# A fused attention and FP4 feed-forward kernel on one core: one loop's instruction order replaced by another on all five engines

### Which function is being tuned?

```python
x = x + tanh(g_xattn) * attention(layernorm(x), ctx, ctx)   # 16 heads of 16, softmax, W_q W_k W_v W_o with biases
x = x + tanh(g_ffn) * ffn(layernorm(x))                     # FP4 in blocks of 16, hidden width 704
# ffn: xq = fp4(x); h = silu(xq @ fp4(w_gate).T) * (xq @ fp4(w_up).T); return fp4(h) @ fp4(w_down).T
```

### Which lines change?

The parts themselves, their tiles and their sizes stay. Their order in the loops of SyncE, GpSimd, ScalarE, VectorE and TensorE is a new one, and RING follows TensorE's. The new iteration starts at `hidden_T 1`, so the parts that stood at the end of the old iteration have a lag larger by one. TensorE's order, with the lag in brackets, before:

scores 1 (4), gate_up 2 (7), xn_T (2), gate_up 3 (7), context_T (2), values 0 (5), scores_T 4 (5), gate_up 4 (7), scores 2 (4), down 0 (9), scores_T 5 (5), down 1 (9), scores_T 6 (5), max_T 0 (4), gate_up 5 (7), hidden_T 0 (8), scores_T 7 (5), queries (2), heads_T 0 (5), values 1 (5), keys (2), heads_T 1 (5), xq_T (6), hidden_T 1 (8), scores 3 (4), scores_T 0 (4), hidden_T 2 (8), v_product (2), scores_T 1 (4), attn_T (5), gate_up 0 (6), max_T 1 (4), scores 0 (3), scores_T 2 (4), gate_up 1 (6), output_product (5), scores_T 3 (4)

and after:

hidden_T 1 (9), v_product (3), attn_T (6), scores_T 1 (5), scores 0 (4), hidden_T 2 (9), gate_up 0 (7), max_T 1 (5), scores_T 2 (5), gate_up 1 (7), output_product (6), gate_up 2 (7), scores 1 (4), scores_T 3 (5), context_T (2), gate_up 3 (7), values 0 (5), scores 2 (4), scores_T 4 (5), xn_T (2), gate_up 4 (7), down 0 (9), scores_T 5 (5), heads_T 0 (5), down 1 (9), scores_T 6 (5), max_T 0 (4), queries (2), scores_T 7 (5), gate_up 5 (7), values 1 (5), hidden_T 0 (8), keys (2), heads_T 1 (5), scores 3 (4), xq_T (6), scores_T 0 (4)

The diff, cut to the ring, SyncE's loop and the first half of TensorE's loop; GpSimd's, ScalarE's and VectorE's loops are reordered in the same manner:

```diff
@@ -220,27 +220,27 @@
             return g if 0 <= g < GROUPS else None
 
 
-        RING = [(7, gu_read, 4, 2),
+        RING = [(9, hqT_lo, 4, 2),
+                (3, v_ready, 1, 1),
+                (6, aT_lo, 1, 1),
+                (9, hqT_lo, 4, 4),
+                (7, gu_read, 4, 1),
+                (7, gu_act, 8, 2),
+                (6, x1_ready, 1, 1),
+                (7, gu_read, 4, 2),
+                (2, cT_lo, 1, 1),
+                (7, gu_read, 4, 3),
                 (2, xnT_lo, 1, 1),
-                (7, gu_read, 4, 3),
-                (2, cT_lo, 1, 1),
                 (7, gu_act, 8, 6),
                 (9, o_ready, 1, 1),
+                (5, attn_ready, 2, 1),
+                (2, qf_ready, 4, 4),
                 (7, gu_read, 4, 4),
                 (8, hqT_lo, 4, 1),
-                (2, qf_ready, 4, 4),
-                (5, attn_ready, 2, 1),
                 (2, kf_ready, 4, 4),
                 (5, attn_ready, 2, 2),
-                (6, xqT_lo, 1, 1),
-                (8, hqT_lo, 4, 2),
-                (8, hqT_lo, 4, 4),
-                (2, v_ready, 1, 1),
-                (5, aT_lo, 1, 1),
-                (6, gu_read, 4, 1),
-                (6, gu_act, 8, 2),
-                (5, x1_ready, 1, 1)]
-        GU2, XNT, GU3, CT, GU4, DN, GU5, HT0, QP, OT0, KP, OT1, XQT, HT1, HT2, VP, AT, GU0, GU1, OP = range(20)
+                (6, xqT_lo, 1, 1)]
+        HT1, VP, AT, HT2, GU0, GU1, OP, GU2, CT, GU3, XNT, GU4, DN, OT0, QP, GU5, HT0, KP, OT1, XQT = range(20)
...
 
             for it in range(ITERS):
-                if (g := group(it, 5)) is not None:
-                    load_residual(g)
+                if (g := group(it, 3)) is not None:
+                    load_ops(g)
                 if (g := group(it, 0)) is not None:
                     load_x(g)
+                if (g := group(it, 9)) is not None:
+                    store(g)
                 if (g := group(it, 2)) is not None:
                     send_q(g, 0)
+                if (g := group(it, 5)) is not None:
+                    load_residual(g)
                 if (g := group(it, 2)) is not None:
                     send_k(g, 0)
...
@@ -1080,80 +1080,80 @@
                 transposes(xn2, XQT).then_inc(xqT_ps, 1)
 
             for it in range(ITERS):
+                if (g := group(it, 9)) is not None:
+                    hidden_T(g, 1, it)
+                if (g := group(it, 3)) is not None:
+                    v_product(g, it)
+                if (g := group(it, 6)) is not None:
+                    attn_T(g, it)
+                if (g := group(it, 5)) is not None:
+                    scores_T(g, 1)
+                if (g := group(it, 4)) is not None:
+                    scores(g, 0)
+                if (g := group(it, 9)) is not None:
+                    hidden_T(g, 2, it)
+                if (g := group(it, 7)) is not None:
+                    gate_up(g, 0, it)
+                if (g := group(it, 5)) is not None:
+                    max_T(g, 1)
+                if (g := group(it, 5)) is not None:
+                    scores_T(g, 2)
+                if (g := group(it, 7)) is not None:
+                    gate_up(g, 1, it)
+                if (g := group(it, 6)) is not None:
+                    output_product(g, it)
+                if (g := group(it, 7)) is not None:
+                    gate_up(g, 2, it)
                 if (g := group(it, 4)) is not None:
                     scores(g, 1)
-                if (g := group(it, 7)) is not None:
-                    gate_up(g, 2, it)
-                if (g := group(it, 2)) is not None:
-                    xn_T(g, it)
+                if (g := group(it, 5)) is not None:
+                    scores_T(g, 3)
+                if (g := group(it, 2)) is not None:
+                    context_T(g, it)
                 if (g := group(it, 7)) is not None:
                     gate_up(g, 3, it)
-                if (g := group(it, 2)) is not None:
-                    context_T(g, it)
                 if (g := group(it, 5)) is not None:
                     values(g, 0)
-                if (g := group(it, 5)) is not None:
-                    scores_T(g, 4)
-                if (g := group(it, 7)) is not None:
-                    gate_up(g, 4, it)
                 if (g := group(it, 4)) is not None:
                     scores(g, 2)
+                if (g := group(it, 5)) is not None:
+                    scores_T(g, 4)
+                if (g := group(it, 2)) is not None:
+                    xn_T(g, it)
+                if (g := group(it, 7)) is not None:
+                    gate_up(g, 4, it)
                 if (g := group(it, 9)) is not None:
                     down(g, 0, it)
...
```

More of the change, by code:

```diff
@@ L384, in _ @@
             for it in range(ITERS):
+                if (g := group(it, 3)) is not None:
+                    load_ops(g)
+                if (g := group(it, 0)) is not None:
+                    load_x(g)
+                if (g := group(it, 9)) is not None:
+                    store(g)
+                if (g := group(it, 2)) is not None:
+                    send_q(g, 0)
                 if (g := group(it, 5)) is not None:
                     load_residual(g)
-                if (g := group(it, 0)) is not None:
-                    load_x(g)
-                if (g := group(it, 2)) is not None:
-                    send_q(g, 0)
                 if (g := group(it, 2)) is not None:
@@ L402, in _ @@
                     load_c(g)
-                if (g := group(it, 2)) is not None:
-                    load_ops(g)
-                if (g := group(it, 8)) is not None:
-                    store(g)
             for r in range(X1_BUFS):
@@ L494, in _ @@
             for it in range(ITERS):
+                if (g := group(it, 7)) is not None:
+                    product_C(g, 0)
+                if (g := group(it, 6)) is not None:
+                    scale_of_squares(g, squares2, var_e2, neg2, rstd2, shift2, ln2, ln2_scale, xn2_ready)
                 if (g := group(it, 4)) is not None:
@@ L500, in _ @@
                     product_A(g, 1)
+                if (g := group(it, 1)) is not None:
+                    scale_and_shift(g, ln1, ln1_scale, mv, var_e, neg, rstd, shift, xn_ready)
                 if (g := group(it, 7)) is not None:
                     product_C(g, 1)
-                if (g := group(it, 1)) is not None:
-                    scale_and_shift(g, ln1, ln1_scale, mv, var_e, neg, rstd, shift, xn_ready)
                 if (g := group(it, 2)) is not None:
                     split_1(qf, qparts, q_split, g, qf_ready)
-                if (g := group(it, 7)) is not None:
-                    block_scale(qh, hq_steps, g)
                 if (g := group(it, 2)) is not None:
@@ L514, in _ @@
                     split_2(qf, qparts, q_split, g)
+                if (g := group(it, 7)) is not None:
+                    block_scale(qh, hq_steps, g)
                 if (g := group(it, 5)) is not None:
@@ L522, in _ @@
                     minus_mean(g, sum2, neg2, ln2, ln2_scale)
-                if (g := group(it, 6)) is not None:
-                    product_C(g, 0)
-                if (g := group(it, 5)) is not None:
-                    scale_of_squares(g, squares2, var_e2, neg2, rstd2, shift2, ln2, ln2_scale, xn2_ready)
         @block.scalar
@@ L634, in _ @@
             for it in range(ITERS):
+                if (g := group(it, 8)) is not None:
+                    up_A(g, 1)
+                if (g := group(it, 6)) is not None:
+                    exponential(g, 6)
+                if (g := group(it, 5)) is not None:
+                    take_mT(g, 0)
+                if (g := group(it, 6)) is not None:
+                    exponential(g, 7)
+                if (g := group(it, 3)) is not None:
+                    project(QP, qf, qparts, bq_t, 0.25, q_ps, q_split, q_out, qf_ready, g)
@@ new lines, in _ @@
+                if (g := group(it, 8)) is not None:
+                    gate_up_C(g, 1)
+                if (g := group(it, 6)) is not None:
+                    take_oT(g, 1)
+                if (g := group(it, 9)) is not None:
+                    hidden_high(g, 0)
+                if (g := group(it, 3)) is not None:
+                    project(KP, kf, kparts, bk_t, 1.0, k_ps, k_split, k_out, kf_ready, g)
+                if (g := group(it, 7)) is not None:
+                    high(xqT[0][:], XQT, xqT_ps, g + 1, gu_ps, 6 * g, xqT_hi)
@@ new lines, in _ @@
+                if (g := group(it, 5)) is not None:
+                    exponential(g, 0)
+                if (g := group(it, 9)) is not None:
+                    hidden_high(g, 1)
+                if (g := group(it, 3)) is not None:
+                    second_part(qf, qparts, q_split, g)
+                if (g := group(it, 3)) is not None:
+                    second_part(kf, kparts, k_split, g)
+                if (g := group(it, 3)) is not None:
+                    take_v(g)
```

(167 more changed lines are left out.)

### Where does the old version spend its time?

How to read it: one execution, slowest core, us unless ns; L and a number is a source line. 1 busy time by engine, 2 the same in 40 slices (tenths; PEclk the granted TensorE clock), 3 DMA queues, 4 the chain that set the end, 5 groups by cost and what they waited for, 6 DMA issues and landing times.

```text
span 1937.5 us, 50315 instructions
## 1 busy us (share of the span) xinstructions
PE 1835.5 (95%) x18232; PEld 1662.3 (86%) x18232; DVE 1757.9 (91%) x2862; ACT 1365.1 (70%) x3349; POOL 1265.9 (65%) x1741
## 2 busy tenths in 40 slices
PE   1579999999999999999999999999999999999987
PEld 1568899999999999999999999989999999999876
DVE  6347999999999999999999999999999999999987
ACT  0457777777777777777777777777777777777652
POOL 2236776767676677767676767777677767676531
PEclk6679999999999999999999999999999999999998
DMA  2476556555654655566555545655655556455300
GB/s 91 96 144 139 115 120 133 124 115 129 127 127 113 134 123 126 116 137 123 119 123 129 124 114 133 127 124 115 134 124 122 119 126 134 116 125 117 67 24 22
DMA packets 206470, 226.32 MB, mean 117 GB/s; under 512 B 27280, under 2 KB 193680, under 8 KB 193936
## 3 DMA queue, kind: packets, MB, share of 16 engines
q1 hardware_dynamic: 199696, 221.53, 52.0%
q10 hardware_dynamic: 6528, 1.57, 0.4%
HBM read 154.34 MB, written 67.11 MB: 114 GB/s over the span
## 4 chain that ended last, share of the span: by engine, by line
PE 90%; DVE 5%; DMA 2%; ACT 1%; issue 1%; SPq 1%; POOL 0%; ACTq 0%; POOLq 0%; DVEq 0%
PE ring L916 56%; PE pv_bank L999 6%; PE st_bank L983 6%; PE s_bank L1011 6%; PE ring L938 6%; PE ring L1031 4%; PE ring L966 3%; PE ring L956 2%; DMA qs<-mT 1%; DVE qh_amax L718 1%; DMA ks<-k_scr 0%; DVE h L724 0%; PE pv_bank L973 0%; DVE h L737 0%; DMA gf<-in_g_ffn_dram 0%
## 5 line engine op out<-in xcount | busy, mean ns | idle before, releaser
L916 PE MATMUL ring<-wguT,xqT 128*128 128x512 f32 (+1 forms) x2304 | 587.6, 391 | 0.9 <-DVE hqT L741 0.7
L626 ACT ACTIVATE pr<-st_bank 128x512 f32<-128x512 f32 x512 | 308.2, 602 | 238.7 <-PE st_bank L983 181.9
L916 PEld LDWEIGHTS ring<-wguT,xqT 128*128 128x128 f32 x2304 | 400.5, 190 | 51.1 <-DVE xqT L741 1.1
L799 DVE TENSOR_REDUCE mneg<-s_bank 128x8 f32<-128x1024 f32 x256 | 309.2, 1208 | 59.6 <-PE s_bank L1011 59.4
L916 PE MATMUL ring<-wdT,hqT 128*128 128x256 f32 x1920 | 253.5, 284 | 0.0
L479 POOL TENSOR_TENSOR h<-u,yh 128x512 f32<-128x512 f32 x128 | 165.0, 1289 | 122.6 <-DVE u L778 107.4
L483 POOL TENSOR_TENSOR h<-u,yh 128x192 f32<-128x192 f32 x128 | 96.9, 757 | 225.9 <-DVE u L783 225.8
L916 PEld LDWEIGHTS ring<-wdT,hqT 128*128 128x128 f32 x1920 | 242.3, 191 | 0.0
L983 PE MATMUL st_bank<-qs,ks 99*128 99x128 bf16 x2048 | 203.3, 222 | 14.8 <-ACT pr L626 9.2
L1011 PE MATMUL s_bank<-ks,qs 96*128 96x128 bf16 x2048 | 159.5, 221 | 8.8 <-DMA ks<-k_scr 7.5
L983 PEld LDWEIGHTS st_bank<-qs,ks 99*128 99x128 bf16 x2048 | 127.1, 98 | 42.1 <-issue 13.0
(11 more groups left out here) (140 smaller groups left out, 4549.9 us busy)
## 6 DMA issues: line engine op xcount, KB each, us to landing
ks<-k_scr SPq DMA_DIRECT2D x384, 128.0 KB, 7.5
q_scr<-qparts SPq DMA_DIRECT2D x384, 64.0 KB
k_scr<-kparts SPq DMA_DIRECT2D x384, 64.0 KB
qs<-q_scr SPq DMA_DIRECT2D x64, 384.0 KB, 5.1
x_in<-in_x_dram SPq DMA_DIRECT2D x64, 256.0 KB, 3.3
c_in<-in_ctx_dram SPq DMA_DIRECT2D x64, 256.0 KB, 3.2
qs<-q_scr SPq DMA_DIRECT2D x64, 256.0 KB, 5.8
x<-in_x_dram SPq DMA_DIRECT2D x64, 256.0 KB, 2.7
```

What stands on the lines that cost most here:

```text
L626: nc.scalar.activation(pr[:, n % PR_BUFS], st_bank[:].rearrange("p (h t) -> p h t", h=4), ACT.Exp).then_inc(p_ready, 1)
L799: dve.tensor_reduce(mneg[:, b, 8 * (i % 2):8 * (i % 2) + 8], s_bank[:].rearrange("p j (h t) -> p (j h) t", t=SEQ), AX.X, ALU.max, negate=T ...
L916: ins = pe.matmul(dst, lhs[a][k], rhs[b][k], start=(first and k == 0 and i == 0), stop=(k == n - 1 and i == 2))
```

### How long did it take before?

| what | value |
|---|---|
| time, median of 3 runs (lowest to highest) | 1940.56 us (1940.05 to 1940.70) |
| profiled execution: its own time / span in the trace | 1939.32 us / 1937.5 us |
| busy: TensorE matmul, VectorE, ScalarE, GpSimd | 1835.5, 1757.9, 1365.1, 1265.9 us |
| busy in the 300 us from 900 to 1200 us: the same four | 300.00, 287.18, 227.03, 214.70 us |
| busy in the first 60 us: the same four | 11.85, 39.13, 10.15, 15.83 us |
| TensorE's share of the chain that ended last | 90% |
| mean granted clock of TensorE, as a share of full speed | 0.971 |

### Faster or slower?

Faster: a run takes 1.1% less time than it did.

The changed kernel took 1918.45 us (median of four runs, 1915.60 to 1921.90), against 1940.3 us for the kernel before, timed beside it. The ratio is 0.9889, with a 95% interval from 0.9872 to 0.9906: 1.1% faster, or 22 us. The forecast was 1923.5 us.

What follows compares the result with a forecast made beforehand. TensorE was taken as the limit at 27.98 us an iteration, VectorE close behind. Handoff terms of 0.24 and 0.20 us were taken as 0.30 us, over 64 iterations 19 us, less 2 us for waits: 1923.5 us, range 1901 to 1951 us.

Steps and rivals of the forecast that it cites:

- TensorE is the limit of every iteration: Steady state: TensorE busy in all 300 us, 27.98 us an iteration; VectorE close behind with 1.2 us of slack.
- turned blocks hand over 0.08 us sooner to a split product than to a scores block: TensorE: 0.35 us against 0.43 us, six such handoffs per iteration instead of three, 0.24 us saved.
- values, moved away from behind turned blocks, saves 0.20 us more: TensorE: values twice behind gate_up instead of turned blocks, two handoffs at 0.10 us, 0.20 us an iteration.
- late start: Values behind gate_up on TensorE: the 0.20 us may stay there instead of being saved; the forecast had no row.
- The sum of 0.30 us an iteration: TensorE: net gain taken from the 0.24 and 0.20 us terms; over 64 iterations 19 us.
- the two terms' sum of 0.44 us: TensorE handoffs per iteration: 0.24 us for turned blocks into split products and 0.20 us for values.
- 64 iterations and 2 us for waits: Whole kernel: 0.30 us over 64 iterations makes 19 us, less 2 us for small waits at the new places.
- filling and emptying hardly change: Pipeline start and end, with setup: expected to hardly change, so no time was counted for them.
- the distance from xn_T to down 0 stays at about seven iterations: Pipeline depth: the reason given for setup, filling and emptying hardly changing.
- the ring or VectorE comes late once per iteration: TensorE waits for a ring bank or split part: 0.6 us net makes 38 us, 1979 us; slower had chance 0.22.

Runs made afterwards that it cites:

- The four variants with the old lags: Kernel before with TensorE reordered: values moved, 0.9977; five moves, 1.0140; those with scores 2 put back, 1.0002; those with one VectorE pair swapped, 0.9961.
- the two with the new lags: Changed kernel, TensorE alone: five pairs of neighbours swapped back, ratio 0.9986; scores 1 and scores 2 put back between split products, ratio 0.9946.
- five moves: Kernel before, TensorE's order alone: both values moves, and scores_T 7, down 0 and gate_up 2 moved ahead of neighbours; 1963.96 us, ratio 1.0140.
- one variant: Kernel before with TensorE's order alone changed, then scores 2 put back ahead of down 0; 1937.66 us, ratio 1.0002.

### Why was the prediction right?

The main cause of the measured 22 us is the order of blocks on TensorE: an iteration of the steady state takes 27.67 us instead of 27.98 us with the same instructions, and over 56 iterations that makes 17.3 us of the 20.8 us by which the profiled span fell. Runs that changed TensorE's order alone show 0.20 of these 0.31 us. In the kernel before, moving values (32 matmuls with 32-column weights) from behind turned blocks (four 128x128 transposes) to behind split products took 0.07 us off, at 0.9977 of the time of the kernel before. In the changed kernel, putting two scores blocks back between split products cost 0.13 us and brought the ratio from 0.9889 to 0.9946 (1927 us). Swapping five pairs of neighbours there, so that a scores block and not a turned block stands ahead of the product, cost 0.22 us (ratio 0.9986, 1934 us). The change itself adds only three such handoffs, two of them by the moves of values; the third is worth about 0.04 us, an estimate from the five swaps.

Some 0.05 us of the rest is a wait for VectorE that the kernel before had in every iteration and the changed kernel has not. It stood between attn_T and gate_up 0. The kernel before, TensorE and VectorE, one fence each, and then VectorE in the changed kernel:

```profile
1015.15 0.60 PE L938 MATMUL ring<-ident,attn 128*128 128x128 f32 x4
1015.57 1.64 PE L916 MATMUL ring<-wguT,xqT 128*128 128x512 f32 x6
```

```profile
1014.75 0.68 DVE L741 TENSOR_TENSOR hqT<-ring,hqT 128x512 fp32r<-128x512 f32 x1
```

```profile
1000.00 0.68 DVE L741 TENSOR_TENSOR hqT<-ring,hqT 128x512 fp32r<-128x512 f32 x1
```

gate_up 0 writes the bank of hidden_T 1, which VectorE reads for the low part until 1015.43 us. gate_up 0 starts 0.146 or 0.147 us after the end of that read in each of the 52 whole iterations from 300 to 1800 us, and its first matmul comes 0.09 us after the last turned one, where the other turned blocks of either kernel hand over to a product after 0.03 us. In the changed kernel the same read ends 0.71 us ahead of gate_up 0, and the handoff takes 0.03 us. So part of the gain does come from a shorter wait for another engine. That the new order on VectorE gives it is argued from these rows: no run changed that order alone. The parts add up to 0.29 of the 0.31 us (0.07, 0.13, 0.04 and 0.05 us).

- The forecast said that TensorE is the limit of every iteration. That held: in the three runs just named an iteration came within 0.05 us of what the handoffs on TensorE were expected to sum to. But that TensorE is busy in all of the 300 us from 900 to 1200 us in both kernels does not show it, since the wait of 0.06 us leaves no idle time there.
- It said that turned blocks hand over 0.08 us sooner to a split product than to a scores block, three times more per iteration, 0.24 us. The handoff was right in kind. Measured, a turned block takes 0.36 us to a product and 0.44 us to a scores block. But the forecast left out that a scores block is 0.03 us faster ahead of a product too, so putting the turned block last is worth 0.04 us net (five swaps, 0.22 us).
- It said that values, moved away from behind turned blocks, saves 0.20 us more, and that this might stay as a late start. It stayed. The two gate_up blocks ahead of values now take 0.19 us longer to the next start, so this term was mis-sized: next to nothing. With only values moved, in the kernel before, an iteration fell by just 0.07 us, and what it saved was the handoff of the turned blocks.
- It had no term for split products that follow each other directly. These were worth 0.17 us an iteration at gate_up 2 and down 0, less some 0.06 us by which the two scores blocks grew. A product behind a small block has its second step 0.08 to 0.09 us late. The change cuts these places from 11 to 9.
- The sum of 0.30 us an iteration met the measured 0.31 us because the net effect was taken below the two terms' sum of 0.44 us and the missing terms, the products behind products and the wait that went, filled the gap. It was not right term by term, and that the sum is so close is luck.
- It took 64 iterations and 2 us for waits and said that filling and emptying hardly change. The steady part covers some 56 iterations, no new wait per iteration shows in the changed kernel, the pipeline filled 5.8 us faster and emptied 2.1 us slower. These errors cancelled in part: the gain came out at 22 us against the 17 us forecast. The reason given, that the distance from xn_T to down 0 stays at about seven iterations, missed 3.65 of the 5.8 us: beyond the seven iterations, down 0 starts 5.50 us after xn_T in the kernel before and 1.85 us after it in the changed one. The rest of the faster filling was not traced. The four variants with the old lags had their first down product at 216 to 218 us, the two with the new lags at 213 us, and the changed kernel at 211 us.
- It named as the way to a loss that the ring or VectorE comes late once per iteration. The change itself avoids this, but the danger was real. A variant with the new neighbours on TensorE only, and all other engines as before, took 1964 us, 1.4% more than the kernel before, for one wait of 0.60 us before down 0. With VectorE freeing that bank one instruction earlier the same variant took 1930 us. So a new order on TensorE is worth what its handoffs say only if the engines that free the banks are ordered to match.

Why small blocks cost at their edges can be read from the steps of single matmuls. These rows are TensorE's timeline in windows of 10 to 20 ns, so that each row shows the matmuls that run in that moment. In the changed kernel, hidden_T 1 into v_product:

```profile
1026.04 0.27 PE L1031 MATMUL ring<-ident,h 128*128 128x128 f32 x1
1026.07 0.48 PE L916 MATMUL ring<-wvT,cT 128*128 128x256 f32 x2
```

The last turned matmul starts at 1026.04 us and the product 0.03 us later. The product's second step comes 0.20 us after its first, and from then on a step is 0.12 us. Between two turned matmuls, and from the last one to a scores block, a step is 0.11 us, and between two scores matmuls 0.055 us. In the changed kernel's gate_up 2, directly behind a product, the second step comes after 0.18 us, and in the kernel before, behind scores, after 0.26 us. In short, the step from a small block into a product is short and the next one long. A product step behind it loses about 0.08 us, and the short step gives back 0.08 us if it replaces a turned block's step, but only 0.03 us if it replaces a scores block's step.

The Trainium skill, "TensorE: Matmul & The Clock Gate", section "LDWEIGHTS (loading the stationary operand)", gives a weight load as its columns divided by 1.2 in nanoseconds; for 128 columns that is an estimate of 107 ns. The trace agrees with 109 ns between turned matmuls, which stream only 128 columns each. The Trainium skill, on the same page, section "Weight-path perf modes — Fast Weight Load (FWL) and DoubleRow", says that loads of 128 weight columns in a type other than float32 run in a faster mode, measured at about twice the speed. The 55 ns of the bf16 scores steps fit it, but here no run separates the load from the stream of 128 columns. That the exposed load is what makes the second step late is argued from these numbers; no run took the load away.

### What carries over to other kernels?

When one engine is busy all the time, its busy share cannot show a gain; read the distance from each block's start to the next start, for each pair of neighbours, and add the whole cycle, the block ahead of the moved one included. On TensorE it paid here to put blocks of short matmuls together, to end such a run with the block whose own step is longest, and to let long products follow each other. Before moving a block earlier, look up who must free its bank and when: one wait of 0.6 us undid the gain of five moves. Where one handoff takes longer than others of its kind, set its start against the end of the read that frees its bank: a wait can stand there without any idle time shown.

### What was not expected of the hardware?

- The rhythm is exact: the period of 28 us repeats to 0.01 us over more than fifty iterations, so that a pair of neighbours can be priced to 0.01 us within one profile. The executions themselves differ by more (the changed kernel from 1915.60 to 1921.90 us), and where that lies was not looked at.
- A wait can be invisible: in one variant down 0 came 0.18 us late without any idle time in the trace, since matmuls print some 0.2 us longer than their step. What gives such a wait away is a fixed distance: in the kernel before and in the four variants made from it, a block that had to wait started 0.145 to 0.148 us after the end of VectorE's read, in all but one of the iterations from 300 to 1800 us.
- The late start of values costs 0.09 to 0.10 us behind a turned block and behind a split product alike, and a turned block behind values takes 0.41 us to a product, 0.05 us more than elsewhere.
